# Head-group sums in two PSUM banks, small transposes in the banks of the maxima

## What was changed

The sums of the head groups go to banks 1 and 0 in turn, so that the first pv of a group waits for the copy of the group before the last one and no longer for that of the last one. The memset that clears them covers both banks and also waits for the last read of the q product. From that memset on, everything that was in bank 0 (mturn of phase 0, accT, attT, proj) takes its turn in the ring of banks 2 and 3 with the maxima; the turned rows of the last chunk and of the first own tile go to banks 2 and 3, outside the count of the ring. The last accT, attT and proj stay in bank 0.

```diff
@@ -56,7 +56,7 @@
 LATE = PHASES - 1
 RUN = 2
 LAG = 4
-LATE_TURN_BANK = 3
+LAST_SUMS = (("accT", LATE, NG - 1), ("attT", OT - 1), ("proj", OT - 1))
 
 
 
@@ -319,11 +319,13 @@
 
 def psum_banks():
 
-    rings = {"up": (2, 3), "k": (2, 3), "max0": (2, 3), "max1": (2, 3), "mturn": (2, 3), "down": (4, 5), "v": (4, 5), "moe": (6, 7), "max0m": (6, 7)}
+    rings = {"up": (2, 3), "k": (2, 3), "max0": (2, 3), "max1": (2, 3), "mturn": (2, 3), "accT": (2, 3), "attT": (2, 3), "proj": (2, 3), "down": (4, 5), "v": (4, 5), "moe": (6, 7), "max0m": (6, 7)}
     used = {2: 0, 4: 0, 6: 0, 8: 0}
     own = {"hid": 2, "hturn": 4, "moe": 6, "down": 7}
     banks = {}
+    summing = False
     for e in ORDER:
+        summing = summing or e[0] == "zero"
         if e[0] in ("hid", "hturn"):
             banks[e] = (own[e[0]] + e[2],)
         elif e[0] in ("moe", "down") and e[1] >= NT:
@@ -331,15 +333,15 @@
         elif e[0] == "s" or e[0] == "v" and e[1] >= NC - 2:
             banks[e] = (4 + used[8] % 4,)
             used[8] += 1
-        elif e[0] == "mturn" and e[1] == 0:
+        elif e[0] == "mturn" and not summing or e in LAST_SUMS:
             banks[e] = (0,)
         elif e[0] in rings:
             ring = rings[e[0]]
             banks[e] = (ring[used[ring[0]] % 2],)
             used[ring[0]] += 1
         elif e[0] == "turn":
-            banks[e] = (LATE_TURN_BANK,) if e[1:] == ("b", NC - 1, 1) else (e[3],)
-        elif e[0] in ("q", "accT", "attT", "proj"):
+            banks[e] = (2 + e[3],) if summing and e[2] <= NC else (e[3],)
+        elif e[0] == "q":
             banks[e] = (0,)
     return banks
 
@@ -544,6 +546,9 @@
 
         def bank_of(event):
             return BANKS[event][0]
+
+        def sums_bank(f, g):
+            return (NG * f + g + 1) % 2
 
         def released(event):
 
@@ -899,7 +904,7 @@
                     act.wait_ge(pv_done, GROUP_END[(t, g)])
                     if t:
                         act.wait_ge(acc_turned, NG * (t - 1) + g + 1)
-                    nc.scalar.copy(sums[:, g], ps[:, 1, g * P:(g + 1) * P]).then_inc(acc_out, 1)
+                    nc.scalar.copy(sums[:, g], ps[:, sums_bank(t, g), g * P:(g + 1) * P]).then_inc(acc_out, 1)
                 elif kind == "factor":
                     g = what[0]
                     act.wait_ge(below_ready, 2 * (g + 1))
@@ -910,7 +915,7 @@
                     act.wait_ge(att_turned, t + 1)
                     if t:
                         act.wait_ge(proj_done, t)
-                    nc.scalar.copy(attT[:], ps[:, 0, 0:KC * P].rearrange("p (k n) -> p k n", k=KC)).then_inc(attT_ready, 1)
+                    nc.scalar.copy(attT[:], ps[:, bank_of(event), 0:KC * P].rearrange("p (k n) -> p k n", k=KC)).then_inc(attT_ready, 1)
 
         @block.vector
         def _(v_):
@@ -1103,12 +1108,13 @@
                 elif kind == "zero":
 
                     v_.wait_ge(xT_lo, TURN[("turn", "b", NC - 2, 1)] + 1)
-                    nc.vector.memset(ps[:, 1, :], 0.0).then_inc(acc_zeroed, 1)
+                    v_.wait_ge(q_rest_done, OT)
+                    nc.vector.memset(ps[:, 0:2, :], 0.0).then_inc(acc_zeroed, 1)
                 elif kind == "accT":
 
                     f, g = what
                     v_.wait_ge(acc_turned, NG * f + g + 1)
-                    heads = ps[:, 0, 0:P].rearrange("p (j r) -> p j r", j=G)[:, :, 0:DH + 1]
+                    heads = ps[:, bank_of(event), 0:P].rearrange("p (j r) -> p j r", j=G)[:, :, 0:DH + 1]
                     group = slice(G * g, G * g + G)
                     summed = heads
                     if f == 1:
@@ -1145,7 +1151,7 @@
                     t = what[0]
                     v_.wait_ge(proj_done, t + 1)
                     v_.wait_ge(x_done, TC * NC)
-                    nc.vector.tensor_tensor(x_own[:, t], ps[:, 0, 0:D], x_own[:, t], ALU.add).then_inc(x2_ready, 1)
+                    nc.vector.tensor_tensor(x_own[:, t], ps[:, bank_of(event), 0:D], x_own[:, t], ALU.add).then_inc(x2_ready, 1)
 
         @block.tensor
         def _(pe):
@@ -1357,18 +1363,18 @@
                     pe.wait_ge(exp_done, e + 1)
                     if e == 0:
                         pe.wait_ge(acc_zeroed, 1)
-                    if n == 0 and NG * f + g:
-
-                        pe.wait_ge(acc_out, NG * f + g)
+                    if n == 0 and NG * f + g >= 2:
+
+                        pe.wait_ge(acc_out, NG * f + g - 1)
                     for j in range(G):
-                        mm = nc.tensor.matmul(ps[32 * j:32 * j + DH + 1, 1, P * g + q0:P * g + P], V[:, kt, G * g + j, :], weights_of(e)[:, j, q0:P],
+                        mm = nc.tensor.matmul(ps[32 * j:32 * j + DH + 1, sums_bank(f, g), P * g + q0:P * g + P], V[:, kt, G * g + j, :], weights_of(e)[:, j, q0:P],
                                               start=(n == 0), stop=(n == TILES - 1))
                     mm.then_inc(pv_done, 1)
                 elif kind == "accT":
                     t, g = what
                     pe.wait_ge(acc_out, NG * t + g + 1)
                     bank_free(event)
-                    nc.tensor.transpose(ps[:, 0, 0:P], sums[:, g], ident[:]).then_inc(acc_turned, 1)
+                    nc.tensor.transpose(ps[:, bank_of(event), 0:P], sums[:, g], ident[:]).then_inc(acc_turned, 1)
                 elif kind == "attT":
                     t = what[0]
                     if t:
@@ -1377,7 +1383,7 @@
                         pe.wait_ge(acc_read, NG)
                     bank_free(event)
                     for k in range(KC):
-                        mm = nc.tensor.transpose(ps[:, 0, P * k:P * k + P], att[:, P * k:P * k + P], ident[:])
+                        mm = nc.tensor.transpose(ps[:, bank_of(event), P * k:P * k + P], att[:, P * k:P * k + P], ident[:])
                     mm.then_inc(att_turned, 1)
                 elif kind == "proj":
                     t = what[0]
@@ -1385,7 +1391,7 @@
                         pe.wait_ge(wo_loaded, 16)
                     bank_free(event)
                     for k in range(KC):
-                        mm = nc.tensor.matmul(ps[:, 0, 0:D], attT[:, k, :], wo[:, k, :], start=(k == 0), stop=(k == KC - 1))
+                        mm = nc.tensor.matmul(ps[:, bank_of(event), 0:D], attT[:, k, :], wo[:, k, :], start=(k == 0), stop=(k == KC - 1))
                     mm.then_inc(proj_done, 1)
```

## The program it belongs to

```python
def ffn(h):                                   # h: 2048 x 256
    route = top_k(h @ gate_w, 2).sum(-1)      # 8 experts
    shared = square(relu(h @ up_w)) @ down_w  # up_w: 256 x 1024
    y = shared + (h @ expert_w) * route
    return layernorm(y) * gamma + beta

x = x + 0.5 * ffn(layernorm(x))
q, k, v = heads(layernorm(x))                 # 16 heads of 16
x = x + softmax(causal(q @ k.T / 4)) @ v @ Wo.T
x = x + 0.5 * ffn(layernorm(x))
```

## The kernel as it stood

| what | value |
|---|---|
| time, median of 3 runs | 282.33 us (281.05 to 282.56) |
| profiled execution, its own time | 280.86 us |
| its span, slowest core | 279.1 us (cores 276.1 to 279.1) |
| granted TensorE clock, cores | 0.994 to 1.000 |
| busy: PE, DVE, ACT, POOL | 93%, 64%, 47%, 15% |
| 140 to 160 us: busy PE, DVE, ACT | 20.00, 14.96, 4.76 us |
| 160 to 180 us | 18.02, 13.80, 9.26 us |
| 200 to 220 us | 19.86, 15.45, 13.14 us |
| 220 to 240 us | 19.10, 17.89, 10.49 us |

### One profiled run, no edit

One profiled execution on the slowest core, in us unless ns is written; L12 is line 12 of the kernel. 1 busy time (PEld: TensorE's weight loads), 2 busy tenths in 40 slices (PEclk: granted clock), 3 DMA queues, 4 the chain that ended last, 5 costly groups with the idle time before them and its releaser, 6 DMA issues.

```text
span 279.1 us, 6017 instructions; the slowest of 8 cores (276.1 to 279.1 us)
## 1 busy us (share of the span) xinstructions
PE 259.3 (93%) x2292; PEld 199.7 (72%) x2292; DVE 178.2 (64%) x514; ACT 131.7 (47%) x295; POOL 43.2 (15%) x110
## 2 busy tenths in 40 slices
PE   7999999999989999999799989899999999879893
PEld 7988887879876788866488868675556454447782
DVE  0445579534767566887458996448977889952223
ACT  2377145962325762216751045564557554347520
POOL 5001200016000052000044531031111101120100
PEclk9999999999999999999999999999999999999998
DMA  5999111398860227700019820439200000000001
GB/s 119 349 215 190 71 33 46 93 195 193 133 113 1 75 71 145 127 0 2 0 29 205 153 40 2 115 115 186 43 4 2 2 2 2 0 4 4 2 0 38
DMA packets 15820, 21.76 MB, mean 78 GB/s; under 512 B 3056, under 2 KB 14064, under 8 KB 15408
## 3 DMA queue, kind: packets, MB, share of 16 engines
q1 hardware_dynamic: 15792, 21.38, 35.0%
HBM read 15.48 MB, written 3.80 MB: 69 GB/s over the span
## 4 chain that ended last, share of the span: by engine, by line
PE 66%; DVE 13%; SPq 6%; issue 5%; DMA 5%; ACT 4%; POOL 0%; DVEq 0%; ACTq 0%; POOLq 0%
PE ps L1176 23%; PE ps L1250 18%; PE ps L1364 7%; PE ps L1318 6%; DMA mask<-in_need_row 5%; PE ps L1348 5%; DVE ps L982 3%; PE ps L1308 2%; PE ps L1168 1%; SPq L616 1%; PE ps L1344 1%; DVE stat L1043 1%; DVE y L1041 1%; DVE yh L1049 1%; ACT relu L823 1%
## 5 line engine op out<-in xcount | busy, mean ns | idle before, releaser
L1250 PE MATMUL ps<-wd,hT 128*128 128x256 f32 x256 | 58.1, 380 | 0.0
L1176 PE MATMUL ps<-xT,wall 128*128 128x512 f32 x192 | 51.8, 415 | 0.7 <-DVE mxp L982 0.6
L1250 PEld LDWEIGHTS ps<-wd,hT 128*128 128x128 f32 x256 | 48.0, 190 | 6.2
L982 DVE CUSTOM_DVE_ANT_0 ps<-ps,mask 128x512 f32<-128x512 f32 x64 | 43.5, 702 | 2.8 <-PE ps L1318 2.6
L1176 PEld LDWEIGHTS ps<-xT,wall 128*128 128x128 f32 x192 | 35.9, 189 | 8.6 <-DVE mxp L982 0.9
L895 ACT ACTIVATE pr<-ps 128x512 f32<-128x512 f32 (+3 forms) x64 | 28.2, 498 | 19.9 <-PE ps L1348 19.6
L1318 PE MATMUL ps<-K,Q 128*128 128x512 bf16 (+1 forms) x64 | 24.7, 388 | 2.6 <-DVE mxp L982 0.9
L1348 PE MATMUL ps<-Q,K 128*128 128x128 bf16 (+6 forms) x384 | 26.2, 206 | 0.0
L1086 DVE TENSOR_REDUCE mxp<-ps 128x1 f32<-128x512 f32 x32 | 21.6, 689 | 6.8 <-PE ps L1318 6.3
L1176 PE MATMUL ps<-wall,xT 128*128 128x264 f32 (+1 forms) x132 | 24.7, 324 | 0.8 <-ACT moe L833 0.5
L1348 PEld LDWEIGHTS ps<-Q,K 128*128 128x128 bf16 x384 | 22.0, 98 | 4.4
(11 more groups left out here) (124 smaller groups left out, 379.1 us busy)
## 6 DMA issues: line engine op xcount, KB each, us to landing
k_parts_d<-parts SPq DMA_DIRECT2D x8, 384.0 KB, 3.1
K<-k_parts_d SPq DMA_DIRECT2D x4, 768.0 KB, 9.0
raw_x<-in_xT SPq DMA_DIRECT2D x8, 256.0 KB, 6.4
K<-ones SPq DMA_DIRECT2D x4, 512.0 KB, 5.9
K<-k_parts_d SPq DMA_DIRECT2D x4, 512.0 KB, 11.6
raw_u<-in_up_w SPq DMA_DIRECT2D x4, 256.0 KB, 6.4
wd<-in_down_w SPq DMA_DIRECT2D x1, 1024.0 KB, 8.6
x<-in_x SPq DMA_DIRECT2D x2, 512.0 KB, 8.0
```

Of the source, the lines that this page charges most:

```text
L982: return nc.vector.tensor_tensor_reduce(scores, scores, mask[:, first:first + w], 1.0, LOWEST, ALU.add, ALU.max, dst)
L1176: mm = nc.tensor.matmul(dst, lhs(a, k), rhs(b, k), start=(n == 0), stop=(n == 3 * len(chunks) - 1))
L1250: mm = nc.tensor.matmul(ps[:, bank_of(ring), 0:D], hid[:, i, P * j:P * j + P], wd[:, i, :], start=(i == 0), stop=(i == IC - 1))
```

## Measured

Change in run time: +2.3%.

| | before | changed |
|---|---|---|
| time, median of 4 runs each | 281.69 us (280.79 to 282.56) | 288.07 us (287.43 to 289.16) |
| ratio to before | | 1.0231, 95% interval 1.018 to 1.0282 |
| profiled execution, its own time | 280.86 us | 287.43 us |
| its span, slowest core | 279.1 us | 285.7 us |
| busy: PE, DVE, ACT | 259.3, 178.2, 131.7 us | 261.4, 179.2, 131.9 us |

The change costs 6.4 us (288.07 - 281.69). Of the 6.6 us by which the span of the slowest core grows, TensorE stands idle for 4.5 us (24.3 us in place of 19.8); its busy time grows by 2.1 us for the same 2292 matmuls. That goes with the stops as well: products that ran into one another, and whose overlap counts once, are pulled apart. So a stop costs 0.07 to 0.25 us more than the wait that the profile shows for it.

A forecast was written before the change was run, and what follows sets the result against it. It took TensorE to bound the stretches where the change acts, and summed 2.5 + 2.1 + 1.0 - 0.3 - 1.1 = 4.2 us slower, giving 286.5 us, between 284.2 and 288.8 us.

The forecast's parts named there:

- TensorE bounds the stretch: Where the change acts, TensorE was taken as the bound: busy 20.00 of 20 us before attention, over 95% from 200 to 240 us.
- Two stops in the feed-forward block: Turns of maxima at 149.45 and 159.22 us wait for VectorE's late reads of their bank: 1.25 and 1.26 us, 2.5 us together.
- Seven transposes of sums among the maxima: In attention each pushes the next maximum product onto the bank of the one just before: 0.3 us each, 2.1 us.
- Third turn, late turned rows and the K products: Third turn, turned rows and the last chunk's two K products, now sharing one bank: estimated at another 1 us of loss.
- 0.3 us off for waits that the new ones absorb: Existing waits on VectorE that the new waits absorb: 0.3 us taken off the loss.
- The second bank wins 1.1 us: First pv of a group waits 1.8 us in all for copies of sums; 1.1 us of that counted as won.
- The larger clearing falls in idle time of VectorE: The larger memset was to fall in idle time of VectorE; no term in the sum.
- The strongest way out: TensorE's stops let VectorE and ScalarE catch up, later waits vanish, 1.8 us come back in full: about 282.5 us.

## Review

### Why the prediction was right

The main cause of the loss is that small products (turns of maxima, transposes of sums, the projection) moved into the ring of two banks in which the maximum products stand. Each of them then waits, or makes the next product wait, for a read that VectorE does late and in order. All the moves together, with the sums left in one bank, put the last transpose of sums 7.71 us later than before; the second bank of sums takes 1.19 us of that back; 6.52 us are left, and the median time rose by 6.4 us, from 281.69 to 288.07 us.

The prediction was 286.5 us, with a range of 284.2 to 288.8 us. The time lies in the range, near its upper end; the loss was forecast at 4.2 us, two thirds of what it is. The time flatters the forecast by 0.6 us, as it was counted up from 282.33 us, the median of the three runs known then. The mechanism was right, the sizes were too small on both sides: the new waits cost 8.5 us where 5.6 us had been counted, and 2.0 us came back where 1.4 us had been.

- **TensorE bounds the stretch, so each stop costs in full: right, but for the 0.8 us below.** With only the turns of maxima moved into the ring, the kernel is 4.56 us late at the first transpose of sums and 4.55 us late at the twelfth, 79 us on. The same wait of 1.2 us for GpSimd ahead of the third turn stands in both kernels, as the chain through VectorE and GpSimd starts from the down-products that TensorE delivers late.
- **Two stops in the feed-forward block, 2.5 us predicted: right, 2.91 us.** Each turn of maxima waited 1.4 us for the read of the product two places before it. The forecast ended the wait with the reduction; the release comes with the read of the accumulator, which ends 0.06 us after it, and TensorE started 0.15 us behind that. With the turns back in bank 0 these 2.91 us are gone.
- **Seven transposes of sums among the maxima, 0.3 us each and 2.1 us in all predicted: right in kind, 2.7 us.** The product behind a transpose takes the bank of the one just before. It shows a wait of 0.25 us behind a masked maximum and of 0.18 us behind a plain one, but starts 0.41 and 0.35 us later than before.
- **Turned attention rows and projection: left out.** In the ring they cost 0.25 and 0.42 us more; the prediction gave them no term.
- **Third turn, late turned rows and the K products, "another 1 us": mis-sized, 2.16 us** from the third turn to the second transpose (45.07 - 22.25 against 40.00 - 19.34). This is the largest miss. The second maximum product behind the turn now stands in the turn's bank and is 0.62 us later. The turned rows are 1.05 us later: they waited 0.87 us for the read of the maximum product just ahead of them, as the three turns added to the ring shift the banks of what follows, and the K product that needs these rows can't start sooner, so none of it came back. The second of the two K products, which now share a bank, adds 0.50 us.
- **0.3 us off for waits that the new ones absorb: right in kind, too small, about 0.8 us.** It came behind the seventh, eighth and ninth transposes. Three times a turn of maxima lost a wait for a maximum read and made good 0.18 us, and once a maximum product made good 0.24 us. Behind the ninth transpose this took back the whole 0.42 us of the new wait.
- **The second bank wins 1.1 us, not the 1.8 us that the waits of the first V products showed: right.** It won 0.97 us between the ninth and the twelfth transpose, and 1.19 us against the kernel with all moves and one bank. The 0.63 us of V products now run ahead of the copy, but the transpose behind them needs that copy and waits 0.72 us for it. The other 0.2 us were won at a V product that had waited 0.11 us for an earlier copy, a wait too short for the list that the prediction went by.
- **The larger clearing falls in idle time of VectorE: right.** It takes 0.91 us, and the next sum of the feed-forward block still waits 0.40 us for TensorE behind it.
- **The strongest way out, that TensorE's stops let the other engines catch up and later waits vanish: it happened only for the 0.8 us above.** In the feed-forward block VectorE, too, waited for TensorE: 1.58 us ahead of the next sum.

The Trainium skill, page "Perfetto Trace Analysis", section "Optimizing Tensor Performance", wants independent matmul groups to rotate through different banks, so that the reading of one overlaps the products of the next. The runs here agree for the sums (1.19 us won). They also show a rotation that cost more than it won: small products that joined a ring whose products are read late stalled TensorE (7.71 us lost).

### What to carry to other kernels

A free bank for one thing is paid for by what has to leave it. Before a product moves to a ring, look up for each event who had the bank last and when that engine, in its own order, reads it; a wait ends with that read and not with the product. Every event added to a ring of two also swaps the banks of all later ones, and the next one added swaps them back, so look through the list of collisions behind it again. The wait that a profile shows is also less than the stop costs: read the start of the same later event in both kernels. And a wait in front of an instruction is worth only what the next user of the same data doesn't wait for anyway.

### What the runs showed of the hardware

TensorE's granted clock fell where the new stops were, on some cores. In the profiled execution of the changed kernel, core 5 shows from 160 to 180 us (columns: stretch, us, busy us of PE, PEld, DVE, ACT, POOL with counts, granted clock, DMA share, GB/s):

```profile
160.00:165.00 5.00, 4.42 (x25) 3.59 (x26) 3.32 (x10) 0.47 (x1) 0.88 (x2) 1.00 0.01 0
165.00:170.00 5.00, 3.34 (x37) 2.58 (x34) 4.03 (x14) 2.64 (x6) 3.01 (x9) 1.00 0.00 0
170.00:175.00 5.00, 4.95 (x65) 4.06 (x65) 2.58 (x6) 1.37 (x5) 0.26 (x1) 0.66 0.01 3
175.00:180.00 5.00, 3.70 (x65) 2.69 (x63) 2.15 (x4) 3.33 (x8) 0.00 (x0) 1.00 0.08 6
```

A mean of 0.66 over 5 us is a part of the stretch at 1.2 GHz and the rest at 2.4 GHz. Ahead of it TensorE had the second stop of 1.4 us and the wait of 1.2 us for GpSimd, and was busy for only 3.34 of 5 us. The first late turned rows start 28.49 us behind maximum product 9 on such a core and 27.10 us on the others, so the fall costs 1.4 us. In the one profiled execution of each kernel it came between 165 and 175 us on 12 of 24 cores in the three kernels that have the two stops (3, 4 and 5 of 8) and on none of 24 in the three that don't. The slowest core of the changed kernel's profiled execution had none, so the 6.52 us above are without it; the slowest cores with the turns of maxima alone in the ring, and with all moves and the sums in one bank, had it. Another fall, between 247 and 260 us, isn't tied to the change: 2 of 8 cores have it before and 1 of 8 with the change.

The Trainium skill, page "TensorE: Matmul & The Clock Gate", section "A second HAM failure mode: psum-queue depth-cycling", tells of short idle times between groups of matmuls, from the cycling of PSUM banks, after which the clock falls again and again. These traces agree in part: two waits of 1.4 us for banks and one of 1.2 us for GpSimd went ahead of the fall, on half of the cores, but it was a single fall there and not one that repeats.
